# Attention with four swapping pairs of PSUM banks, and a projection in which ScalarE rounds q, k and h and normalises x

## The edit

Projection: ScalarE instead of VectorE writes the rounded part of h and the rounded part of q and k (now straight from the transposed PSUM bank), and normalises x, as x * rstd + shift, with the shift made by a small VectorE product. The order of the lists changes. Attention: the separate banks for numerators and denominators become one pair among four; the pair that holds sums changes its role with one of the score pairs at every chunk. The totals are copied in one operation into two alternating buffers. The sums lag the scores by four steps instead of two. VectorE raises a whole step (128x2048) in one operation, or one half of it where ScalarE takes the other (every third key block off the diagonal), and masks the diagonal's corner after the raising, once a step.

```diff
@@ -348,6 +350,7 @@
                     t = s - 3
                     wait(pe, qkn_ready, t + 1)
                     wait(pe, qkT_ready, t)
+                    wait(pe, round_ready, t)
                     for c in range(QK // P):
                         mm = pe.transpose(qkT_ps[:, c * P:(c + 1) * P], qkn[:, c * HPG:(c + 1) * HPG, :], ident[:, :])
                     mm.then_inc(turned, 1)
@@ -384,34 +387,34 @@
                                       table[:, 1:2, 0:HALF].broadcast_to([P, QKH, HALF]), ALU.mult)
                     dve.tensor_tensor(rot_sin[:, :, HALF:D], qk_ps[odd][:, :, 0:HALF],
                                       table[:, 1:2, HALF:D].broadcast_to([P, QKH, HALF]), ALU.mult).then_inc(parts_ready, 1)
-                if live(s + 1):
-                    t = s + 1
-                    wait(dve, hT_ready, t + 1)
-                    wait(dve, v_summed, t - 1)
-                    dve.tensor_copy(hT_parts[odd][0][:, :, :], hT[:, :, :]).then_inc(hT_rounded, 1)
+                if live(s + 2):
+                    t = s + 2
+                    wait(dve, x_loaded[par], dmas(t, par) + 16)
+                    wait(dve, xrstd_done, t)
+                    dve.bn_stats(x_stats[:, :], x_in[par][:, :]).then_inc(xstat_done, 1)
                 if live(s - 2):
                     t = s - 2
                     wait(dve, csq_ready, t + 1)
                     dve.tensor_reduce(hvar[:, :], csq[:, :, :], AX.X, ALU.add).then_inc(hvar_ready, 1)
                 if live(s + 2):
                     t = s + 2
-                    wait(dve, x_loaded[par], dmas(t, par) + 16)
-                    wait(dve, xrstd_done, t)
-                    dve.bn_stats(x_stats[:, :], x_in[par][:, :]).then_inc(xstat_done, 1)
                     wait(dve, xstat_done, t * 2 + 1)
-                if live(s - 3):
-                    t = s - 3
-                    wait(dve, qkT_ready, t + 1)
-                    wait(dve, round_stored[odd], dmas(t, odd))
-                    dve.tensor_copy(qk_round[odd][:, :, :].rearrange("p c n -> p (c n)"), qkT[:, :]).then_inc(round_ready, 1)
-                if live(s + 2):
-                    wait(dve, xn_ready, s + 2)
+                    wait(dve, xn_ready, t)
                     dve.sem_inc(aggregate_open, 1)
                     dve.bn_aggr(x_mv[:, :], x_stats[:, :]).then_inc(xstat_done, 1)
+                if live(s - 1):
+                    t = s - 1
+                    wait(dve, rot_ready, t + 1)
+                    dve.tensor_reduce(hsum[:, :], rot[:, :, :], AX.X, ALU.add).then_inc(hsum_done, 1)
                 if live(s - 2):
                     t = s - 2
                     wait(dve, hstd_ready, t + 1)
                     dve.reciprocal(hrstd[:, :], hstd[:, :]).then_inc(hrstd_ready, 1)
+                if live(s - 1):
+                    t = s - 1
+                    wait(dve, hsum_done, t + 1)
+                    wait(dve, cent_ready, t)
+                    dve.tensor_scalar(hmean[:, :], hsum[:, :], 1.0 / D, None, ALU.mult).then_inc(hmean_ready, 1)
                 if live(s + 2):
                     t = s + 2
                     wait(dve, xstd_done, t + 1)
@@ -425,16 +428,7 @@
                 if live(s + 2):
                     t = s + 2
                     wait(dve, xrstd_done, t + 1)
-                    wait(dve, xT_ready, t - 1)
-                    dve.tensor_scalar(xn[par][:, :], x_in[par][:, :], x_mv[:, 0:1], x_rstd[:, :],
-                                      ALU.subtract, ALU.mult).then_inc(xn_ready, 1)
-                if live(s - 1):
-                    t = s - 1
-                    wait(dve, rot_ready, t + 1)
-                    dve.tensor_reduce(hsum[:, :], rot[:, :, :], AX.X, ALU.add).then_inc(hsum_done, 1)
-                    wait(dve, hsum_done, t + 1)
-                    wait(dve, cent_ready, t)
-                    dve.tensor_scalar(hmean[:, :], hsum[:, :], 1.0 / D, None, ALU.mult).then_inc(hmean_ready, 1)
+                    dve.tensor_scalar(x_shift[:, :], x_mv[:, 0:1], x_rstd[:, :], -1.0, ALU.mult, ALU.mult).then_inc(xshift_done, 1)
             steps(dve, step)
@@ -442,6 +436,11 @@
         def _(act):
             def step(s, par):
                 odd = 1 - par
+                if live(s - 1):
+                    t = s - 1
+                    wait(act, v_summed, t + 1)
+                    wait(act, v_stored[odd], dmas(t, odd))
+                    act.activation(v_out[odd][:, :], v_ps[:, :], ACT.Copy).then_inc(v_ready, 1)
                 if live(s + 1):
                     t = s + 1
@@ -456,26 +455,37 @@
                     wait(act, cent_ready, t + 1)
                     wait(act, hvar_ready, t)
                     act.activation(csq[:, :, :], cent[par][:, :, :], ACT.Square).then_inc(csq_ready, 1)
+                if live(s + 1):
+                    t = s + 1
+                    wait(act, hT_ready, t + 1)
+                    wait(act, v_summed, t - 1)
+                    act.activation(hT_parts[odd][0][:, :, :], hT[:, :, :], ACT.Copy).then_inc(hT_rounded, 1)
                 if live(s - 3):
                     t = s - 3
                     wait(act, turned, t + 1)
-                    wait(act, round_ready, t)
                     wait(act, rest_ready, t)
                     act.activation(qkT[:, :], qkT_ps[:, :], ACT.Identity, bias=keep["qk_bias"][:, :],
                                    scale=keep["qk_scale"][:, :]).then_inc(qkT_ready, 1)
-                if live(s - 1):
-                    t = s - 1
-                    wait(act, v_summed, t + 1)
-                    wait(act, v_stored[odd], dmas(t, odd))
-                    act.activation(v_out[odd][:, :], v_ps[:, :], ACT.Copy).then_inc(v_ready, 1)
                 if live(s - 2):
                     t = s - 2
                     wait(act, hvar_ready, t + 1)
+                    wait(act, hrstd_ready, t)
                     act.activation(hstd[:, :], hvar[:, :], ACT.Sqrt, bias=eps[:, :], scale=1.0 / D).then_inc(hstd_ready, 1)
                 if live(s + 2):
                     t = s + 2
                     wait(act, xstat_done, t * 2 + 2)
                     act.activation(x_std[:, :], x_mv[:, 1:2], ACT.Sqrt, bias=eps[:, :]).then_inc(xstd_done, 1)
+                if live(s - 3):
+                    t = s - 3
+                    wait(act, round_stored[odd], dmas(t, odd))
+                    act.activation(qk_round[odd][:, :, :].rearrange("p c n -> p (c n)"), qkT_ps[:, :], ACT.Identity,
+                                   bias=keep["qk_bias"][:, :], scale=keep["qk_scale"][:, :]).then_inc(round_ready, 1)
+                if live(s + 2):
+                    t = s + 2
+                    wait(act, xshift_done, t + 1)
+                    wait(act, xT_ready, t - 1)
+                    act.activation(xn[par][:, :], x_in[par][:, :], ACT.Identity, bias=x_shift[:, :],
+                                   scale=x_rstd[:, :]).then_inc(xn_ready, 1)
             steps(act, step)
...
-        QBUF, SQBUF, POWBUF, LAG = 2, 4, 12, 5
-        SCOREBUF = 3
-        WEIGH_LAG = 2
+        QBUF = 2
         PAIR = 2
         HALVES = HPG // PAIR
+        SQBUF, POWBUF = 8, 12
+        SCOREBUF = 3
+        WEIGH_LAG = 4
         PIECES = 4
         PIECE = CHUNK // PIECES
-        APART = 3
...
-        num = sb("num", [P, CHUNK])
-        den = sb("den", [P, CHUNK])
-        score_ps = [ctx.enter_context(nc.psum_tensor(f"score_ps{i}", [P, PAIR, CHUNK], F32)) for i in range(SCOREBUF)]
-        num_ps = ctx.enter_context(nc.psum_tensor("num_ps", [P, CHUNK], F32))
-        den_ps = ctx.enter_context(nc.psum_tensor("den_ps", [P, CHUNK], F32))
+
+        pair_ps = [ctx.enter_context(nc.psum_tensor(f"pair_ps{i}", [P, PAIR, CHUNK], F32)) for i in range(SCOREBUF + 1)]
...
-        diagonals = [u for u in range(U) if steps[u // HALVES][1] >= BPC * steps[u // HALVES][0]]
...
+        def swap_after(j):
+
+            u = HALVES * (chunk_end[j] + WEIGH_LAG + 1) + 1
+            return u + -u % SCOREBUF
+
+        def sums_ps(j):
+
+            return pair_ps[SCOREBUF if j % 2 == 0 else 0]
+
+        def score_ps(u):
+
+            if u % SCOREBUF > 0:
+                return pair_ps[u % SCOREBUF]
+            swaps = sum(swap_after(j) - U <= u for j in (NCH - 1,)) + sum(swap_after(j) <= u for j in range(NCH - 1))
+            return sums_ps(swaps)
+
...
+        def wait_powers(eng, g, st):
+
+            wait(eng, dve_powers, g * S + (st + 1))
+            if st in by_act:
+                wait(eng, act_powers, g * AP + up_to(by_act, st))
+
...
+        NORMAL_AT = [chunk_end[j] + WEIGH_LAG + 2 for j in range(NCH)]
...
             def scores(g, u):
-                st, half = u // HALVES, u % HALVES
+                st, part = u // HALVES, u % HALVES
                 j, i = steps[st]
...
-                wait(pe, squares_ready, g * U + (u - SCOREBUF + 1))
+                swapped = [j for j in range(NCH) if u in (swap_after(j), swap_after(j) - U)]
+                if swapped:
```

(163 more changed lines are left out.)

6 lines of the change are left out of this document (3 added, 3 removed).

## The computation

```python
x = L0_attn_x                                        # (1, 4096, 512)
mod = (silu(c) @ wmod).reshape(1, 6, 1, -1)          # sa, ca, ga, sb, cb, gb
h = layernorm(x) * (1 + ca) + sa
q, k, v = split(h @ w_qkv, 3)                        # 16 heads of 32
q, k = head_layernorm(rope(q)), head_layernorm(rope(k))
a = tril((q @ k.T) ** 4)
att = (a / a.sum(-1)) @ v
x = x + ga * (att @ w_out)
h = layernorm(x) * (1 + cb) + sb
g = silu(h @ w_gate) * (h @ w_up)                    # 512 -> 2048
g = keep_the_2_largest_of_every_4(g)
x = x + gb * (g @ w_down)
```

## The kernel as it stood

| what | value |
|---|---|
| time, median of 3 runs | 3192.18 us (3191.31 to 3195.02) |
| the profiled execution's own time, its span | 3190.31 us, 3188.8 us |
| TensorE, VectorE, ScalarE, GpSimd busy | 92%, 73%, 54%, 10% |
| projection, start of the hvar reduction of two successive steps | 202.01 us, 214.10 us |
| ScalarE's operations of one step there: hT, csq, qkT, v_out, hstd, x_std | 1.50, 1.06, 1.19, 0.59, 0.32, 0.29 us |
| squares of 128x1024 on ScalarE; powers of 128x1024 on VectorE | 1025 ns; 1217 ns |

### Profiler output for the unedited kernel

The page is one execution under the profiler, slowest core; times in us unless marked ns, Lnnn a source line. Parts: engine busy times, 40 slices in busy tenths (PEclk is TensorE's granted clock), DMA queues, the critical chain, the costliest instruction groups (busy, mean ns, idle before and its releaser), DMA issues. The chain is left out here.

```text
span 3188.8 us, 64959 instructions
## 1 busy us (share of the span) xinstructions
PE 2936.1 (92%) x25008; PEld 1647.0 (52%) x25008; DVE 2312.2 (73%) x3105; ACT 1731.8 (54%) x2156; POOL 321.1 (10%) x207
## 2 busy tenths in 40 slices
PE   6888969999899998999989998699999999999997
PEld 4777733344456665665656565234444444444443
DVE  4999978987888878888788887576455554545453
ACT  2433447888788887888878887342222222222221
POOL 2767730000000000000000000110000000000000
PEclk8999979999999999999999999799999999999999
DMA  4333342201221012210131100321010101001000
GB/s 147 87 90 90 93 117 58 54 28 28 58 55 38 28 28 62 55 48 15 28 78 38 58 18 8 112 86 36 5 40 1 41 1 40 26 15 40 1 14 14
DMA packets 161860, 149.86 MB, mean 47 GB/s; under 512 B 79649, under 2 KB 128801, under 8 KB 161569
## 3 DMA queue, kind: packets, MB, share of 16 engines
q1 hardware_dynamic: 152288, 112.27, 12.4%
q0 software_dynamic: 9280, 33.56, 3.1%
HBM read 103.84 MB, written 41.94 MB: 46 GB/s over the span
## 5 line engine op out<-in xcount | busy, mean ns | idle before, releaser
L756 ACT ACTIVATE squares<-score_ps 128x1024 f32<-128x1024 f32 (+3 forms) x1152 | 1075.4, 954 | 271.2 <-PE score_ps L688 250.1
L861 DVE TENSOR_TENSOR powers<-squares 128x1024 f32<-128x1024 f32 x708 | 838.8, 1217 | 221.3 <-ACT squares L756 219.4
L709 PE MATMUL num_ps<-powers,v_grp 128*32 128x512 f32 (+3 forms) x4608 | 739.0, 566 | 91.8 <-ACT den L748 59.8
L720 PE MATMUL den_ps<-powers,ones 128*32 128x512 f32 (+3 forms) x4608 | 718.8, 565 | 0.0
L1090 PE MATMUL ring<-hT_mid,w_gate 128*128 128x512 f16 x1536 | 359.6, 385 | 21.7 <-DVE hid L1302 12.4
L1193 ACT ACTIVATE silu<-ring,unscale 128x512 f32<-128x512 f32 x128 | 87.7, 685 | 527.7 <-PE ring L1090 527.7
L688 PE MATMUL score_ps<-q_stack,k_stack 128*32 128x512 f16 (+3 forms) x4096 | 373.8, 359 | 0.0
L1090 PE MATMUL ring<-hT_mid,w_up 128*128 128x512 f16 x1536 | 352.6, 379 | 0.0
L1104 PE MATMUL y_ps<-w_down,kept 128*128 128x512 f16 x1536 | 340.1, 382 | 10.6 <-DVE kept L1342 10.6
L709 PEld LDWEIGHTS num_ps<-powers,v_grp 128*32 128x32 f32 x4608 | 224.6, 110 | 209.7 <-DVE powers L851 62.0
L688 PE MATMUL score_ps<-first_q,k_stack 128*32 128x512 f16 (+3 forms) x3072 | 324.4, 359 | 0.0
(11 more groups left out here) (148 smaller groups left out, 3408.6 us busy)
## 6 DMA issues: line engine op xcount, KB each, us to landing
k_stack<-qk_scr SPq DMA_DIRECT2D x112, 128.0 KB, 4.5
x_in<-in_x SPq DMA_DIRECT2D x32, 256.0 KB, 2.9
v_scr<-v_out SPq DMA_DIRECT2D x32, 256.0 KB, 2.0
qk_scr<-qk_round SPq DMA_DIRECT2D x32, 256.0 KB, 2.6
qk_scr<-qk_rest SPq DMA_DIRECT2D x32, 256.0 KB, 2.8
first_q<-qk_scr SPq DMA_DIRECT2D x64, 128.0 KB, 3.3
v_grp<-v_scr SPq DMA_DIRECT2D x32, 256.0 KB, 4.7
q_stack<-qk_scr SPq DMA_DIRECT2D x64, 128.0 KB, 3.2
```

The lines of the kernel that those rows point to most:

```text
L709: mm = pe.matmul(num_ps[hh * D:(hh + 1) * D, n0:], v_grp[:, i, hh * D:(hh + 1) * D], powers[u % POWBUF][:, h, n0:], start=(i == 0), stop=( ...
L720: mm = pe.matmul(den_ps[hh * D:(hh + 1) * D, n0:], ones[:, :], powers[u % POWBUF][:, h, n0:], start=(i == 0), stop=(st == chunk_end[j]))
L756: act.activation(squares[u % SQBUF][:, :, n0:], score_ps[u % SCOREBUF][:, :, n0:], ACT.Square).then_inc(squares_ready, 1)
L861: dve.tensor_tensor(powers[u % POWBUF][:, :, :], sq, sq, ALU.mult).then_inc(dve_powers, 1)
```

## Forecast, written ahead of the run

VectorE was taken to bound the projection (TensorE next) and TensorE the attention, with the MLP left as it is. 3192 - 45 (projection) - 60 (attention) = 3087 us, range 3045 to 3130 us.

## On the chip

The kernel now needs 2.3% less time.

The changed kernel takes 3119.89 us (median; 3119.62 to 3121.38), against 3192.35 us before: ratio 0.9774, 95% interval 0.9762 to 0.9786, 72.5 us less.

| stage | before | after |
|---|---|---|
| last qk_rest starts | 445.6 us | 455.0 us |
| first score starts | 451.1 us | 460.5 us |
| attention | 1530.3 us | 1456.5 us |
| rest, to the end | 1207.4 us | 1202.8 us |
| span | 3188.8 us | 3119.8 us |

The account below looks back on a forecast made before the run.

Parts of the forecast that it names:

- 45 us to the projection: Projection: gain from a step shortened by 1.5 us, over 30 steps.
- 60 us to the attention: Attention: gain summed as 70 - 15 + 17 - 10 (what stays) - 3, about 60 us.
- about 2.7 us of casts and normalising: Projection, VectorE: loses 0.42, 1.85 and 0.54 us, gains one tiny product; about 2.7 us less a step.
- 10.6 us a step: Projection: new step length taken, down from 12.09 us, with TensorE as the next bound.
- 10.0 us at full clock: Projection: TensorE's bound on a step at full clock, against 10.9 us at clock 0.92.
- The worst case that the forecast named: ScalarE makes x late, steps grow to 12.6 us, late squares hold TensorE: about 3,210 us; slower by over 0.2%, chance 0.04.
- 70 us of waits for the copy: Attention, new query blocks: TensorE's waits for ScalarE's copy of old sums, 55.7 us plus 14.1 us at weight loads.
- 15 us as returning for squares at the swap: Attention: the bank swap leaves a wait for one square at most, under 0.5 us in the mean, some 15 us.
- the 17.0 us that TensorE's matmuls waited: Attention: waits for the diagonal's powers, most of which the lag of four steps should take.

## Looking back

### Why the time was forecast well and the projection was not

The forecast time, 3087 us, with a range of 3045 to 3130 us, held the measured 3119.89 us, in part by luck. It gave 45 us to the projection and 60 us to the attention; between the profiled executions the projection lost 9 us and the attention gained 74 us. The two errors have opposite signs: with the attention's gain as forecast, the lost projection alone would have put the time at about 3134 us, outside the range.

**The main cause of the gain** is in the attention: TensorE waits less for powers, by the longer lag, and less where one chunk of queries follows another, by the swap of banks together with the longer lag. With VectorE raising the two halves of a step one by one, and both the swap and the lag undone (sums in one fixed pair of banks, two steps behind the scores), the changed kernel took 3223.14 us; with the swap alone 3207.70 us (15.4 us less); with both 3124.14 us (99.0 us less). With the lag of four steps but the sums in one fixed pair, and whole steps raised in one operation, it took 3162.85 us, about 60 us less than with neither, and 43.0 us more than with the swap. So the lag is the larger part (an estimate, as joining the halves, worth 4 us at this lag, is mixed in), and the two together bring some 25 us more than the sum of each alone.

The swap needs the lag. At lag two it only puts another wait in place of the one for the copy: 61.4 us in 29 waits for the squares of the scores in the pair that is taken over, against 68.6 us in 29 waits for the copy without it. At the longer lag, 28 pauses at the starts of chunks, 63.2 us together, became 25 waits of 21.3 us together. Why the squares come so late at lag two was not tried. With the swap alone the weight loads also still waited for powers, 71.1 us in 119 waits for the diagonal's and 67.1 us in 43 for the others.

The kernel before with the longer lag alone gained only 9.8 us, 3193.46 to 3183.64 us. Its waits for powers of the diagonal went, and TensorE's busy time in the attention fell from 1433.5 to 1406.6 us, but its idle time rose from 97.3 to 114.7 us: the 24 waits for ScalarE's copy of the sums grew from 55.7 to 73.5 us, now about 3.1 us each, and waits for q of 21.6 us in all came up.

**The projection: the step that failed.** The forecast read that VectorE, busy 94 of 100 us, set the step of 12.09 us, and that with about 2.7 us of casts and normalising taken off it TensorE would be next, at 10.6 us a step. VectorE was relieved, and by more than forecast: its busy time a step fell from 11.4 us (94 of 100 us, at 12.09 us a step) to 7.0 us (56 of 100, at 12.34), which is 4.4 us and not 2.7. One row of the normalising, 0.54 us, had stood for a mean of 1.44 us, and the product that makes the normalised q and k, which stayed on VectorE, fell from 2.28 to 1.23 us:

```profile
L423 DVE TENSOR_TENSOR qkn<-cent,hrstd 128x1024 f32<-128x1024 f32 x8 | 18.2, 2280 | 0.0
...
L429 DVE TENSOR_SCALAR xn<-x_in,x_mv,x_rstd 128x512 f32<-128x512 f32 x8 | 11.5, 1439 | 0.0
```

```profile
L426 DVE TENSOR_TENSOR qkn<-cent,hrstd 128x1024 f32<-128x1024 f32 x8 | 9.8, 1225 | 0.0
```

The first two rows are of the kernel before, the last of the kernel after, 200 to 300 us of each. What had made the two operations long was not tried. But the change also moved GpSimd's rest of q and k to the end of its list, and VectorE's statistics of x towards the front. The store of that rest stands ahead of the next load of x in SyncE's queue, so the load went out late and VectorE waited for it 5.4 us a step: 140.2 us in 26 waits, and a step of 12.34 us. With this store issued a step later, behind the load, the kernel took 3045.29 us, 74.6 us less, with a step of 9.71 us and TensorE busy 100 of 100 us at full clock. So the relief was real and the bound on TensorE too (10.0 us at full clock was the estimate); the order of the DMA queue, which the forecast put at nothing, was the step that failed. The estimate of 10.6 us also erred in taking the clock of 0.92 half over: once TensorE had no pauses, its clock was 1.00. The worst case that the forecast named, x late for the transposes and a longer step, did happen (12.34 us; it said 12.6 us), but ScalarE was not the cause: it was busy 56 of 100 us.

**The attention: right in kind, small in size.** The forecast took 70 us of waits for the copy as going, and 15 us as returning for squares at the swap. After the change the matmuls' waits for squares were 21.3 us, and for the totals at the scores 9.7 us: twice the 15 us, so this term was too small as well, against the gain. It gave the diagonal's powers only the 17.0 us that TensorE's matmuls waited. The weight loads had waited for powers of the diagonal another 52.8 us in 92 waits and for the others 30.1 us, in the same stretch of the kernel before, and after the change 7.3 us for the diagonal's:

```profile
PEld num_ps L709 <- DVE powers L851: 52.8, 92, 2.4
...
PEld num_ps L709 <- DVE powers L861: 30.1, 17, 3.7
```

This was the term of the gain that was sized too small. The lag was thus not a small addition: undoing it cost 83.6 us with halves, and 170.1 us with joined operations.

**A cost that was missed.** At the start of a group's second chunk TensorE now waits for q, 19.9 us in four waits. After the one of 5.06 us that ends at 830.12 us, the granted clock was 0.50 for the next 5.2 us, and eight matmuls took 1.93 us. The release of a q buffer hangs on the lagging numerators, so the longer lag releases it later, and the first chunk has only four steps. In the kernel before with the longer lag alone the same waits appear, 21.6 us in four; with the swap and the lag of two none longer than 0.8 us is left. What the wait costs in all was not tested alone.

**Joining the raising** of two halves brought 4 us at most at the longer lag (3124.14 against 3119.89 us) and cost 82 us at the shorter one. It is something that the lag has to pay for, not a source of the gain.

**Clock.** The granted clock falls to its lower level after some of the pauses and not after others of the same length. In the kernel before with the longer lag, after one pause of 3.13 us eight matmuls took 1.93 us at a granted clock of 0.50, that is 1.2 of 2.4 GHz; after another of 3.13 us they took 1.06 us at 1.00. After pauses of 0.29 and 0.77 us in the changed kernel they took 1.06 us at 1.00. On TensorE's timeline from 500 us to the end of the attention, 22 of the 32 pauses with the longer lag alone lasted 3 us or more, against 3 of 61 before and 3 of 56 after the change. Yet the clock is at most a small part of why the longer lag alone gave so little. Over the attention its granted clock rounds to 0.98, as before. Over the whole execution it was 0.963 against 0.967, by which an estimate gives the clock 13 us at most (0.004 of 3184 us), where undoing the lag in the changed kernel cost 83.6 us. For the swap at the longer lag the clock counts for more: in the kernel with the sums in one fixed pair it was 0.97 over the attention, against 0.99, and of the 46 us that this attention was longer, 28 us were idle and 18 us were longer busy time. The Trainium skill's page "TensorE: Matmul & The Clock Gate" (section "What's actually happening") says that "the default state is throttled, and activity releases the throttle"; the trace agrees, with 0.50 after 5.06 us without matmuls and 1.00 after the short pauses.

**Open.** With swap, lag and joining all undone, what is left of the change is slower than before (3223.14 against 3193.46 us), of which the projection explains 7 to 9 us. Which of the moved operations (ScalarE's share of the raising, the normalising in successive steps, the mask after the raising) costs the other 22 us or so was not tried. The changed kernel with the fixed pair of banks is also 20.8 us faster than the kernel before with the longer lag (3162.85 against 3183.64 us), though its projection ends later; it copies the sums in one operation instead of two, among other things, and which of them does it was not tried. Nor was why the stage after the attention became 4.6 us shorter.

### What to carry to other kernels

When work is taken off the bound engine, follow every load through the queue that issues it, as far as the waits of the instructions ahead of it: a list reordered on one engine moves a wait into a queue that the change never touches. A remedy for one wait may give little until another wait goes (the swap brought 15.4 us at the lag of two steps and 43.0 us at four), so test the pair as well as each alone. And count the waits of the weight loads beside those of the matmuls, since the busy time shown can hide them.

### What the runs showed of the hardware that had not been expected

- Elementwise operations of VectorE and GpSimd change length with what runs beside them. In the kernel before, the same normalising of x on VectorE took 0.54 us in one step and 2.34 us in the next, where GpSimd's rest of q and k was running. Its scaling of q and k took 2.28 us in the mean before and 1.23 us after, while GpSimd's centring, now beside it, went from 1.92 to 2.80 us. No experiment isolates this.
- The granted clock does not go by TensorE's idle share alone. Between 200 and 300 us it was 0.92 before with 10.2 us idle, 0.95 after the change with 15.5 us idle, and 1.00 with the load of x ahead and nothing idle. In the attention one pause of 3.13 us was followed by a clock of 0.50 and another of the same length by 1.00.
